# First stage of a graph kernel: the Gram's cross products moved to their own banks, with new lags and slots

### What is the reference?

```python
h = relu(layernorm(x))                      # x: (64, 128, 512), eps 1e-5
x = x + L0(h, adj, bias)
h = relu(layernorm(x))
x = x + L1(h, adj, W_lang, W_grav, W_V, W_O, gate_logit, log_sigma)

# inside L0; xn is h transposed to (N=512, B=64, L=128)
x_norm = xn / max(norm(xn, axis=-1), 1e-12)
mean_sim = einsum('nbl,mbl->nm', x_norm, x_norm) / B     # the Gram: 512 x 512
idx = top_k(mean_sim, k + 1)                             # k = 153
A = mean_sim kept at the k neighbours of each row that are not the row itself
An = dinv[:, None] * A * dinv[None, :]
xw = einsum('nbl,lo->nbo', xn, adj)
out = einsum('sd,sbl->dbl', An, xw) + bias
# L1: two attention-like similarity products per sample, row-stochastic and causal,
# mixed by a gate, applied to h @ W_V.T, then W_O
```

### What was edited?

A sample's Gram contribution was, per block row i, hi.hi, hi.lo and lo.hi over the columns from the diagonal on. Now it is hi.hi from the diagonal on, hi.lo beyond the diagonal block in the same bank, and hi.lo of the columns up to and including the diagonal block in a separate accumulator (CROSS, the unused parts of banks 1 to 3 and bank 7). All three use the hi block as weights. After the last sample CROSS is copied to SBUF and added to the Gram with its transpose, by fp32 matmuls against the identity, before the ReLU.

The broadcast and normalisation come 14 slots after the squares instead of 13. The rounding and the remainder are placed two slots behind the normalisation in their engines' order, where they stood in its slot, and the Gram five slots behind the broadcast instead of three. The normalised tiles and both parts have six buffers instead of four. ScalarE makes h and the square of slot n+1 in slot n; before, h was three and the square two slots ahead. The statistics, the split of the inverse norms and the other small VectorE operations stand in other slots. The sums of squares of the weights stand one slot later.

```diff
--- before.py
+++ after.py
@@ -38,8 +38,11 @@
 NC = N // P
 G = 4
 S1 = 8
-LAG = 13
-GRAM_LAG = 3
+LAG = 14
+BACK_LAG = 2
+GRAM_LAG = 5
+XN_BUF = 6
+PART_BUF = 6
 RING = 16
 KEEP = max(int(N * 0.3), 1)
 HIGH_BITS = 14
@@ -127,9 +130,10 @@
 
         hr = carve("one", RING * N)
         hsq = [carve("one", N) for _ in range(4)]
-        xn = [carve("one", N) for _ in range(4)]
-        xn_hi = [carve("one", N // 2, F16) for _ in range(4)]
-        xn_lo = [carve("one", N // 2, F16) for _ in range(4)]
+        hsq_all = arena[:, RING * N:RING * N + 4 * N]
+        xn = [carve("one", N) for _ in range(XN_BUF)]
+        xn_hi = [carve("one", N // 2, F16) for _ in range(PART_BUF)]
+        xn_lo = [carve("one", N // 2, F16) for _ in range(PART_BUF)]
         stats = carve("one", 6 * S1).rearrange("p (k s) -> p k s", s=6)
         moments = carve("one", 2 * S1).rearrange("p (k s) -> p k s", s=2)
         var_eps = carve("one", S1)
@@ -214,6 +218,8 @@
 
 
         GRAM = [bank[i][:, 0:N - P * i] for i in range(NC)]
+        CROSS = [bank[1][:, N - P:N], bank[2][:, N - 2 * P:N], bank[3][:, N - 3 * P:N], bank[7][:, 0:N]]
+        cross = [hsq_all[:, i * (i + 1) // 2 * P:(i + 1) * (i + 2) // 2 * P] for i in range(NC)]
         RB = [bank[4], bank[5]]
         SS = bank[6][:, 0:P]
         GL, GG, XB, VB, WB, YB, TB, SB = bank
@@ -239,7 +245,7 @@
         h_done, sq_done, ss_mm, ss_done, ln_done, r0_done = map(sem, ("h_done", "sq_done", "ss_mm", "ss_done", "ln_done", "r0_done"))
         newton, r_split, r_done, pick_ok = map(sem, ("newton", "r_split", "r_done", "pick_ok"))
         rb_mm, xn_done, xhi_done, xlo_done = map(sem, ("rb_mm", "xn_done", "xhi_done", "xlo_done"))
-        gram_done = sem("gram_done")
+        gram_done, cross_ok, sim_full = sem("gram_done"), sem("cross_ok"), sem("sim_full")
         xn_free = sem("xn_free")
 
         upper, mirror_mm, sim_done, search, topk = map(sem, ("upper", "mirror_mm", "sim_done", "search", "topk"))
@@ -381,7 +387,7 @@
             def low_part(q):
                 pool.wait_ge(xhi_done, q + 1)
                 pool.wait_ge(xn_free, q + 1)
-                gp.tensor_tensor(xn_lo[q % 4], xn[q % 4], xn_hi[q % 4], ALU.subtract).then_inc(xlo_done, 1)
+                gp.tensor_tensor(xn_lo[q % PART_BUF], xn[q % XN_BUF], xn_hi[q % PART_BUF], ALU.subtract).then_inc(xlo_done, 1)
 
             for s in range(2):
                 at = s * S1
@@ -389,13 +395,11 @@
                 gp.tensor_tensor(rstd_all[:, at:at + G], var_eps[:, 0:G], minus_half[:, 0:G], ALU.pow).then_inc(first_half, 1)
                 pool.wait_ge(s_vareps, s + 1)
                 gp.tensor_tensor(rstd_all[:, at + G:at + S1], var_eps[:, G:S1], minus_half[:, G:S1], ALU.pow).then_inc(s_rstd, 1)
-            for s in range(1, NS + 2):
-                for k in range(S1):
-                    q = s * S1 + k - LAG
-                    if k == 5 and s + 1 < NS:
-                        rstd_of(s + 1)
-                    if 0 <= q < B:
-                        low_part(q)
+            for n in range(S1, B + LAG + BACK_LAG):
+                if n % S1 == 5 and n // S1 + 1 < NS:
+                    rstd_of(n // S1 + 1)
+                if n >= LAG + BACK_LAG:
+                    low_part(n - LAG - BACK_LAG)
 
             def h_low(b, j):
                 pool.wait_ge(hf_ok, b + 1)
@@ -486,56 +490,37 @@
                 act.wait_ge(ln_done, s + 1)
                 sc.activation(r0, rl, ACT.Exp, scale=-0.5).then_inc(r0_done, 1)
 
-            def back(q, j):
+            def back(q):
                 act.wait_ge(xn_done, q + 1)
                 act.wait_ge(xn_free, q + 1)
-                sc.copy(xn_hi[j % 4], xn[j % 4]).then_inc(xhi_done, 1)
-
-            def step1(s, ahead, slots):
-
-
-                for k in range(S1):
-                    if k in slots:
-                        back(s * S1 + k - LAG, (k - LAG) % S1)
-                    if k == 0 and slots:
-                        inverse_norm(s - 1)
-                    if ahead and k < S1 - 3:
-                        make_h_1(s, k + 3)
-                    if ahead and k < S1 - 2:
-                        square(s, k + 2)
-                    if ahead > 1 and k == S1 - 2:
-                        make_h_1(s + 1, 0)
-                        make_h_1(s + 1, 1)
-                        square(s + 1, 0)
-                    if ahead > 1 and k == S1 - 1:
-                        make_h_1(s + 1, 2)
-                        square(s + 1, 1)
+                sc.copy(xn_hi[q % PART_BUF], xn[q % XN_BUF]).then_inc(xhi_done, 1)
+
+            def slot(n):
+
+                s, k = n // S1, n % S1
+                if 0 <= n - LAG - BACK_LAG < B:
+                    back(n - LAG - BACK_LAG)
+                if k == 1 and 0 < s <= NS:
+                    inverse_norm(s - 1)
+                if n + 1 < B:
+                    make_h_1((n + 1) // S1, (n + 1) % S1)
+                    square((n + 1) // S1, (n + 1) % S1)
+                if s == NS and 1 < k <= 5:
+                    if k == 2:
+                        act.wait_ge(w_in, 64)
+                    w = k - 2
+                    sc.activation((t_hi + t_lo)[w][:].rearrange("p c m -> p (c m)"), raw[w][:].rearrange("p c m -> p (c m)"),
+                                  ACT.Square, accum_out=w_sq[:, w:w + 1]).then_inc(wsq_ok, 1)
 
             make_h_1(0, 0)
-            make_h_1(0, 1)
             square(0, 0)
-            make_h_1(0, 2)
-            square(0, 1)
-            step1(0, 2, ())
-
+            for n in range(S1):
+                slot(n)
             act.wait_ge(gate_mm, 1)
             sc.activation(gates[:, 0:1], SB[:, 0:1], ACT.Exp, scale=-1.0).then_inc(gate_e, 1)
             sc.activation(gates[:, 1:2], SB[:, 1:2], ACT.Exp, scale=-2.0).then_inc(gate_e, 1)
-            step1(1, 2, range(LAG - S1, S1))
-            for s in range(2, NS - 1):
-                step1(s, 2, range(S1))
-            step1(NS - 1, 1, range(S1))
-            for k in range(S1):
-                back(NS * S1 + k - LAG, (k - LAG) % S1)
-                if k == 0:
-                    inverse_norm(NS - 1)
-                if 0 < k <= 4:
-                    if k == 1:
-                        act.wait_ge(w_in, 64)
-                    sc.activation((t_hi + t_lo)[k - 1][:].rearrange("p c m -> p (c m)"), raw[k - 1][:].rearrange("p c m -> p (c m)"),
-                                  ACT.Square, accum_out=w_sq[:, k - 1:k]).then_inc(wsq_ok, 1)
-            for k in range(LAG - S1):
-                back((NS + 1) * S1 + k - LAG, (k - LAG) % S1)
+            for n in range(S1, B + LAG + BACK_LAG):
+                slot(n)
 
             def make_h(b, j, load_parity, loaded):
 
@@ -555,7 +540,10 @@
                 sc.activation(xw_hi[j % 2], WB[:], ACT.Copy, scale=XW_SCALE / (H_SCALE * ADJ_SCALE)).then_inc(xwhi_ok, 1)
 
             for i in range(NC):
-                act.wait_ge(gram_done, i + 1)
+                act.wait_ge(gram_done, min(i + 2, NC))
+                sc.copy(cross[i], CROSS[i]).then_inc(cross_ok, 1)
+            for i in range(NC):
+                act.wait_ge(sim_full, i + 1)
                 sc.activation(sim[:, i, i * P:N], GRAM[i], ACT.Relu,
                               scale=1.0 / (B * XN_SCALE * XN_SCALE)).then_inc(upper, 1)
 
@@ -817,38 +805,37 @@
 
             def normalise(q, j):
                 dve.wait_ge(rb_mm, q + 1)
-                if q >= 4:
-                    dve.wait_ge(xlo_done, q - 3)
-                    dve.wait_ge(xhi_done, q - 3)
-                ve.scalar_tensor_tensor(out=xn[j % 4], in0=h_tile(q), scalar=XN_SCALE * SS_SCALE ** 0.5,
+                if q >= XN_BUF:
+                    dve.wait_ge(xlo_done, q - XN_BUF + 1)
+                    dve.wait_ge(xhi_done, q - XN_BUF + 1)
+                ve.scalar_tensor_tensor(out=xn[q % XN_BUF], in0=h_tile(q), scalar=XN_SCALE * SS_SCALE ** 0.5,
                                         in1=RB[j % 2][:], op0=ALU.mult, op1=ALU.mult).then_inc(xn_done, 1)
 
 
-            at_slot = ((0,), (1,), (2, 3), (4, 5), (6, 7), (), (), ())
+            at_slot = ((0,), (1, 2), (3,), (4, 5), (6, 7), (), (), ())
 
             def step1(s, ahead, slots):
                 for k in range(S1):
                     q = s * S1 + k - LAG
+                    if k in slots:
+                        normalise(q, q)
                     if k == 0 and slots and not (isinstance(s, int) and s == 1):
                         sum_squares(s - 1)
-                    if k in slots:
-                        normalise(q, (k - LAG) % S1)
-                    if k == 1 and slots:
+                    if k == 2 and slots:
                         refine(s - 1)
-                    if ahead and k == S1 - 2:
-                        x_nmr(s + 1)
+                    if k == 3 and slots:
+                        high_part_r(s - 1)
+                    if k == 5 and slots:
+                        lower_parts_r(s - 1)
                     if ahead:
```

(38 more changed lines are left out.)

### What does the profiler show before the change?

The page is one execution under the profiler, slowest core; times in us unless marked ns, Lnnn a source line. Parts: engine busy times, 40 slices in busy tenths (PEclk is TensorE's granted clock), DMA queues, the critical chain, the costliest instruction groups (busy, mean ns, idle before and its releaser), DMA issues.

```text
span 1091.0 us, 19281 instructions
## 1 busy us (share of the span) xinstructions
PE 986.5 (90%) x7008; PEld 569.3 (52%) x7028; DVE 778.2 (71%) x1701; ACT 601.4 (55%) x1047; POOL 229.5 (21%) x239
## 2 busy tenths in 40 slices
PE   3799898536789999999999999999999999999994
PEld 1355455323445565555555555555555555555552
DVE  6888866999744576767677676767667676766756
ACT  6677675996345454555545455454545455554521
POOL 2455554002211111111111111211111121111100
PEclk9999999767689999999999999999999999999997
DMA  7323720000000002102020211202020120201002
GB/s 255 108 105 117 257 92 1 1 1 0 1 1 2 1 1 78 48 31 78 2 78 2 77 40 39 79 1 77 2 77 33 46 77 2 77 2 39 14 27 78
DMA packets 27905, 55.82 MB, mean 51 GB/s; under 512 B 1060, under 2 KB 1188, under 8 KB 27812
## 3 DMA queue, kind: packets, MB, share of 16 engines
q1 hardware_dynamic: 27812, 54.60, 14.4%
HBM read 37.81 MB, written 16.78 MB: 50 GB/s over the span
## 4 chain that ended last, share of the span: by engine, by line
PE 56%; issue 10%; POOL 2%; DVE 2%; ACT 2%; DVEq 0%; ACTq 0%; POOLq 0%
PE bank L1270 18%; PE bank L1271 17%; PE bank L1272 17%; PE bank L1505 2%; PE bank L1453 2%; POOL arena L404 1%; ACT arena L719 1%; POOL arena L428 1%; DVE xr L1235 0%; ACT arena L725 0%; DVE arena L1117 0%; DVE arena L1138 0%; ACT arena L546 0%; DVE arena L1180 0%; DVE arena L1213 0%
## 5 line engine op out<-in xcount | busy, mean ns | idle before, releaser
L1270 PE MATMUL bank<-arena 128*128 128x128 f16 (+2 forms) x832 | 194.9, 258 | 6.3 <-DVE arena L1117 3.5
L404 POOL TENSOR_TENSOR arena<-arena 128x512 f16<-128x512 f32 x64 | 79.1, 1237 | 569.6 <-ACT arena L546 496.0
L1271 PE MATMUL bank<-arena 128*128 128x128 f16 (+2 forms) x832 | 194.5, 258 | 0.0
L1272 PE MATMUL bank<-arena 128*128 128x128 f16 (+2 forms) x832 | 190.3, 257 | 0.0
L725 ACT ACTIVATE arena<-bank 128x512 f16<-128x512 f32 x128 | 76.2, 596 | 104.2 <-PE bank L1272 104.1
L1117 DVE SCALAR_TENSOR_TENSOR arena<-bank,arena 128x512 f16<-128x512 f32 x128 | 87.9, 687 | 61.4 <-ACT arena L725 61.2
L712 ACT ACTIVATE arena<-bank,bias_col,undo 128x512 f32<-128x512 f32 x64 | 49.7, 777 | 147.1 <-PE bank L1272 147.1
L1270 PEld LDWEIGHTS bank<-arena 128*128 128x128 f16 x832 | 81.7, 98 | 49.6 <-issue 10.6
L1271 PEld LDWEIGHTS bank<-arena 128*128 128x128 f16 x832 | 81.7, 98 | 35.6 <-issue 1.0
L1271 PE MATMUL bank<-wvo_lo,arena 128*128 128x512 f16 x256 | 97.8, 382 | 0.0
L1272 PE MATMUL bank<-wvo_hi,arena 128*128 128x512 f16 x256 | 97.7, 382 | 0.0
(11 more groups left out here) (256 smaller groups left out, 2225.7 us busy)
## 6 DMA issues: line engine op xcount, KB each, us to landing
xr<-in_x SPq DMA_DIRECT2D x31, 1024.0 KB, 5.4
out_x<-xr SPq DMA_DIRECT2D x15, 1024.0 KB, 4.3
xr<-in_x SPq DMA_DIRECT2D x2, 512.0 KB, 4.4
raw<-in_L_gnn_W_lang SPq DMA_DIRECT2D x1, 1024.0 KB, 7.8
raw<-in_L_gnn_W_grav SPq DMA_DIRECT2D x1, 1024.0 KB, 10.3
raw<-in_L_gnn_W_V SPq DMA_DIRECT2D x1, 1024.0 KB, 13.5
raw<-in_L_gnn_W_O SPq DMA_DIRECT2D x1, 1024.0 KB, 14.9
out_x<-xr SPq DMA_DIRECT2D x4, 256.0 KB, 2.1
```

The costliest lines, as they stand in the source:

```text
L404: gp.tensor_tensor(h_lo[j % 2], hf[j % 2], h_hi[j % 2], ALU.subtract).then_inc(hlo_ok, 1)
L1270: mm(out_, lh, rh, start=start, stop=False, **kw)
L1271: mm(out_, lh, rl_, start=False, stop=False, **kw)
L1272: return mm(out_, ll, rh, start=False, stop=stop, **kw)
```

### How long did it take before?

| | |
|---|---|
| time, median of three runs (lowest to highest) | 1093.27 us (1092.92 to 1093.52) |
| profiled execution, its span | 1092.8 us, 1091.0 us |
| busy over the span: PE, DVE, ACT, POOL | 90%, 71%, 55%, 21% |
| weight loads of the broadcasts, first and last start | 30.2 us, 178.6 us |
| normalisations, first and last start | 31.9 us, 179.1 us |
| 128-column fp32 matmuls of the weights (8 matmuls, 2 records each) | 2.1 us busy |
| `bn_stats` of 128x512, mean | 683 ns |
| normalisation of 128x512, mean | 682 ns |
| h, square, rounding on ScalarE, mean | 806, 615, 610 ns |
| remainder on GpSimd, mean | 1165 ns |

### What was predicted before the run?

The prediction took TensorE to set the stage's pace, with three engines level after the change. From 1093.3 us it took 10 us gained and added 5 us of closing work: 1088.3 us, range 1082 to 1095 us.

### What happened to the run time?

Slower: a run takes 1.1% more time than it did.

| | before | after |
|---|---|---|
| time, median (lowest to highest) | 1093.1 us (1092.73 to 1093.52) | 1104.9 us (1103.97 to 1105.09) |
| profiled execution, its span | 1092.8 us, 1091.0 us | 1105.09 us, 1103.2 us |
| first broadcast's weight load | 30.2 us | 32.3 us |
| last broadcast's weight load | 178.6 us | 184.5 us |
| last matmul of the last Gram, start | 185.78 us | 193.60 us |

The changed kernel is slower: ratio 1.0106, 95% interval 1.0093 to 1.0118. The last row of the table holds all of it: 12.3 us are lost by the mirrored Gram, and from there to the end of the span both kernels take 903.5 us within 0.2 us. By the differences of the rows, 2.1 us are lost ahead of the first broadcast, 3.8 us between the first and the last broadcast, 1.9 us from there to the last Gram matmul, and 4.5 us behind it.

The account below looks back on a forecast made before the run.

Parts of the forecast that it names:

- TensorE sets the pace, so fewer Gram columns shorten the step: Steady steps: 2.31 us slots plus a 1.90 us wait make 20.4 us; shorter Gram saves about 0.21 us per sample.
- The wait shrinks but stays: TensorE's wait for the split inverse norms, 1.90 us per step before, was to become shorter without vanishing; no new size given.
- the main case: Whole kernel: 10 us gained by the last Gram, 5 us added behind it, 1088.3 us; faster 0.70.
- The estimate of 18.4 us per step: Steady step of eight samples, with TensorE needing 16.8 us, VectorE 16.8 and ScalarE 15.9 us before gaps.
- The fifty slots from the first broadcast on: Main stretch of the stage: fifty slots at 2.3 us, from about 31.5 us to near 146 us.
- The closing work: Between last Gram and transposes: four ScalarE copies (about 1.3 us) and 14 fp32 matmuls (3.7 us), 5 us, all showing.
- The longer fill: Stage's ends: first broadcast from 30.2 to about 31.5 us; finally 14 slots at 1.64 us, five Grams at 1.42 us.
- The stated way to slower: Split just before its slot, ScalarE one slot ahead: 2.9 us stall, 19.7 us step, about 1096 us; slower 0.17.

### Why was the prediction wrong?

The forecast was 1088.3 us, faster; the kernel takes 1104.9 us, 11.8 us more than before. The main cause is the new order of the work, for which the forecast put down little more than 1.3 us of later start and a longer end. With the Gram of before and the new order alone the kernel took 1110.38 us, 17.3 us more than before: TensorE was stopped longer in each step, with a slow clock behind some of the stops, and the stage's two ends were longer. The shorter Gram did not make up for it. With the new Gram alone (two passes, hi.hi and hi.lo, instead of three), in the old order, a step of eight samples takes 20.21 us, exactly as before, and the kernel 1094.54 us. In the new order the Gram saves 5.5 us (1110.38 to 1104.9 us).

- **"TensorE sets the pace, so fewer Gram columns shorten the step" was wrong, and all else hung on it.** It was read from a TensorE slot (one sample) of 2.31 us and a 1.90 us wait for VectorE's split of the inverse norms. That wait was the sign that TensorE had time to spare. What closes at 20.2 us is a ring without the Gram: VectorE's layernorm shift, about 5 us of ScalarE up to the exp, VectorE's Newton step 6.1 us behind the start of the shift, 11.9 us of VectorE up to the next variance, GpSimd's power of it (1.64 us), and the next shift. When VectorE's statistics were shortened by 3.2 us per step in the kernel with the two-pass Gram alone, the step fell to 18.02 us. Taking 1.7 us of matmuls off each step had done nothing. In the new order TensorE does stand in the ring: a step at full clock fell from 21.3 us with the three-pass Gram to 20.0 us. The gain was there, but the order had cost more before.
- **"The wait shrinks but stays" was wrong.** The forecast itself said that the split stands directly ahead of the slot that needs it, but set no price by it in the main case. The split comes behind the normalisation of the sixth slot of a step (slot 5), which waits for that slot's broadcast; so it ends at the earliest about 2.8 us after that broadcast, and TensorE's slot lasts 2.09 us. That alone is a stop of 0.7 us. In the trace VectorE is also late with its statistics (the normalisation starts 1.78 us behind its broadcast and not 0.4 us), and the split takes 2.29 us and not 1.47 us beside GpSimd's work. TensorE's last two slots of a step come into the ring, since the next sums of squares wait behind them in its order. The wait grew to 2.6 to 3.7 us. At full clock a step is then 16.9 us of slots and 3.1 us of wait, 20.0 us: all that the matmuls saved against the kernel before went into the wait. With the slow clock, two points on, the mean became 21.7 us. With the Newton step and the split moved ahead, the lower parts by two slots, and nothing else changed, the step was 20.0 us and the kernel took 1100.36 us: 4.5 us of the 11.8 us.
- **The estimate of 18.4 us per step was too low by 3.3 us.** It came from busy times (41.1 us of VectorE and 38.9 us of ScalarE in 50 us), which cannot show a ring. Even with the split moved ahead the step stopped at 20.0 us. The fifty slots from the first broadcast on took 128.6 us, forecast 115 us; that is most of the 17 us by which the last Gram came later than forecast.
- **A cost that was left out: TensorE's clock.** Behind three of five waits the granted clock was 0.66 for 5 us, and a slot took 3.55 us instead of 2.1 us; those steps took 21.3 to 23.4 us, the one without the slow clock 20.0 us. With the wait filled by 14 needless matmuls the clock stayed at 1.00 and a step took 20.3 us instead of 21.7 us; the kernel took 1103.25 us, 1.6 us less.
- **The closing work was right.** Forecast 5 us, measured 4.5 us, and all of it shows: the mirrored Gram came 1.4 us later with the two-pass Gram alone, which had gained 3.1 us ahead of it.
- **The longer fill was a little undersized.** The first broadcast came 2.1 us later (forecast 1.3 us). From the last broadcast to the last Gram matmul the kernel takes 9.1 us, close to the forecast (1.64 + 5 x 1.42 = 8.7 us), and 1.9 us more than before. Both parts are read from the traces of before and after; no kernel took them away alone.
- **The stated way to slower was the right one, too mild.** It named a stall of 2.9 us per step and a step of 19.7 us, for 1096 us. The stall was of that size, and a step at full clock took 20.0 us; the mean was 21.7 us because of the slow clock, which it left out.

What stays open: with the split moved ahead the kernel is still 5.8 us slower than with the two-pass Gram alone. Of this the traces show 1.2 us at the first broadcast and about 2.8 us between the last broadcast and the mirrored Gram. ScalarE's lead of one slot was not isolated; TensorE waited up to 2.19 us for squares there, but the step was no longer than before the change.

### What carries over to other kernels?

A short wait that recurs on the busiest engine, once per period, can mean that the period is set by a ring through the other engines; follow the ring from one event to its next occurrence and check whether the work to be saved stands in it. In an in-order pipeline the result that a slot needs must not be placed behind an instruction that itself waits for the slot just ahead: the distance then has a floor (here 2.8 us against a slot of 2.09 us), however idle the engine is. When a change shortens the work and also moves it, price the move by itself. A stall of about 3 us on TensorE can have a second price, the slower clock behind it.

### What did the runs show of the hardware?

Small VectorE instructions took far longer beside some of GpSimd's work. The four lower parts of the split, on VectorE (DVE), beside GpSimd (POOL), in the timeline of the kernel after:

```profile
93.36 1.64 POOL L385 TENSOR_TENSOR rstd_all<-arena,minus_half 128x8 f32<-128x8 f32 x1 [2.98 <-DVE arena L768]
...
93.98 2.29 DVE L803 SCALAR_TENSOR_TENSOR arena<-arena,is_lower 32x128 bf16<-32x128 bf16 x4
94.96 3.43 POOL L390 TENSOR_TENSOR arena<-arena 128x512 f16<-128x512 f32 x3
```

and in the kernel before, where no GpSimd instruction ran from 108.62 to 111.65 us:

```profile
108.74 1.47 DVE L815 SCALAR_TENSOR_TENSOR arena<-arena,is_lower 32x128 bf16<-32x128 bf16 x4
```

Four instructions took 1.47 us alone and 2.29 us here. In the kernel whose statistics were cut to 128 columns they took 3.04 us; single ones range from 0.34 to 1.32 us. Taken one by one, the first three here start at 93.98, about 94.35 and 94.72 us, at the pace they have alone, though GpSimd's power of 128x8 lasts until 95.00 us. The fourth starts at 95.10 us, inside GpSimd's remainder of 128x512 (94.96 to 96.12 us), and ends at 96.27 us:

```profile
95.10 1.17 DVE L803 SCALAR_TENSOR_TENSOR arena<-arena,is_lower 32x128 bf16<-32x128 bf16 x1
```

In the 3.04 us of the other kernel two of the four stand so beside remainders. The Trainium skill (SBUF — State Buffer, SBUF: two separate sides) says that a VectorE instruction with two SBUF inputs and a GpSimd instruction that reads SBUF exclude each other for their whole length. The trace agrees for the remainder, whose end at 96.12 us the fourth one outlasts by 0.15 us; it does not for the recorded length of the power, inside which three ran unhindered. Moving the split next to GpSimd's remainders thus adds to the wait, here by 0.8 to 1.6 us.

The clock did not follow the length of the wait. It fell to 0.66 behind waits of 2.91, 2.64 and 3.26 us and stayed at 1.00 behind 3.67 and 3.12 us in the same kernel; in the kernel before, with waits up to 1.90 us, every window from 50 to 175 us shows 1.00. With the two-pass Gram alone it fell to 0.66 (90 to 95 us) behind a wait of 2.27 us, and the step was 20.21 us all the same, since TensorE's slots had slack in that ring. With the split moved ahead it was 0.74 from 130 to 135 us behind a wait of 1.24 us, and had stayed at 1.00 behind one of 2.19 us.
